# The eighth batch's right factor: two chunks scaled by ScalarE a batch ahead, their diagonals moved ahead of c11, and t1 cast earlier

## The diff under test

ScalarE scales chunks 0 and 1 of batch 7's right factor into `rtmp` at the end of its work on batch 5. VectorE adds their diagonals ahead of c11's two finishing operations, no longer behind t3's low part. VectorE still scales chunks 2 and 3. In ScalarE's batch 6, t1's cast moves from behind all four casts of the factor (and behind s4's) to between the second and the third, ahead of block b's evacuation.

```diff
--- before.py
+++ after.py
@@ -580,11 +580,14 @@
                 if n < B and b - 1 in FAST:
                     r_high(n, 0)
                     r_high(n, 1)
+                    x_high(b, "t1")
                     evacuate_block(b, "b", 2, 1, 1)
                     r_high(n, 2)
                     r_high(n, 3)
-                q_high(b, "s4")
-                x_high(b, "t1")
+                    q_high(b, "s4")
+                else:
+                    q_high(b, "s4")
+                    x_high(b, "t1")
                 q_high(b, "a22")
                 if n == B or b - 1 not in FAST:
                     evacuate_block(b, "b", 2, 1, 1)
@@ -606,6 +609,10 @@
                     q_high(n, "s2")
                     q_high(n, "s3")
                     q_high(n, "s1")
+                    for kc in range(RTMP):
+                        act.wait_ge(r_lo, (n + 1) * KC + kc + 1 - RTMP)
+                        nc.scalar.activation(rtmp[:, kc], w1s[:, kc], ACT.Copy,
+                                             scale=ys[:, ORDER[n + 1], kc:kc + 1]).then_inc(r_scaled, 1)
                     return
                 x_high(b, "t4")
                 if n in FAST:
@@ -713,6 +720,12 @@
                     scaled.then_inc(r_eyed, 1)
                     return
                 scaled.then_inc(r_scaled, 1)
+                r_eye(b, kc)
+
+            def r_eye(b, kc):
+
+                n = b * KC + kc
+                slot = rtmp[:, kc % RTMP]
                 dve.wait_ge(r_scaled, n - KC + 1)
                 blk = slot[:, kc * P:(kc + 1) * P]
                 nc.vector.scalar_tensor_tensor(blk, ident[:], dinv[:, ORDER[b], kc:kc + 1], blk, ALU.mult,
@@ -1000,10 +1013,18 @@
                 if b - 1 not in FAST:
                     x_low(b, "t2")
                     q_low(b, "s1")
+                if n < B and b - 1 in FAST:
+                    r_eye(n, 0)
+                    r_eye(n, 1)
                 finish_block(b, "c11", 1, "a", 0, 0)
                 x_low(b, "t3")
                 if n < B and b - 1 in FAST:
-                    r_build(n)
+                    r_low(n, 0)
+                    r_scale(n, 2)
+                    r_low(n, 1)
+                    r_scale(n, 3)
+                    r_low(n, 2)
+                    r_low(n, 3)
                     x_low(b, "t1")
                     q_low(b, "s4")
                 else:
```

## What the kernel has to compute

```python
# layer 0: a base matrix plus a low-rank part made from the condition
ae = layernorm(cond, ln_g, ln_b)
h = gelu(ae @ w1 + b1)
x_a, x_b = split(h @ w2 + b2)                 # each (b, 512, 8)
layer = base_layer + einsum('bdr,bkr->bdk', x_a, x_b)
x = x + (x + einsum('btc,bco->bto', x, layer))
# layer 1: a weight whose rows are scaled by the condition, columns normalised
ys = cond / sqrt(512)
d = rsqrt(einsum('bi,io->bo', ys * ys, weight * weight) + 1e-8)
x = x + einsum('bsi,io->bso', x * ys[:, None, :], weight) * d[:, None, :]
```

## Baseline

| | us |
|---|---|
| Median of 3 runs | 294.41 |
| Lowest, highest | 293.48, 294.57 |
| The profiled execution's own time | 293.39 |
| Its span in the profile | 291.7 |
| TensorE matmul busy | 285.8 (98%) |
| VectorE busy | 214.6 (74%) |
| ScalarE busy | 159.8 (55%) |
| GpSimd busy | 18.1 (6%) |

### Profiler output for the unedited kernel

How to read it: one execution, slowest core, us unless ns; L and a number is a source line. 1 busy time by engine, 2 the same in 40 slices (tenths; PEclk the granted TensorE clock), 3 DMA queues, 4 the chain that set the end, 5 groups by cost and what they waited for, 6 DMA issues and landing times.

```text
span 291.7 us, 3812 instructions
## 1 busy us (share of the span) xinstructions
PE 285.8 (98%) x1388; PEld 223.7 (77%) x1388; DVE 214.6 (74%) x329; ACT 159.8 (55%) x243; POOL 18.1 (6%) x35
## 2 busy tenths in 40 slices
PE   8999999999999999999999999999999999899995
PEld 8775566657688888888888888888888888688783
DVE  4988342237577899994699988766787988887982
ACT  4763141316373648774548865634784573853771
POOL 5000000000130202000202000020000000000000
PEclk9999999999999999999999999999999999999999
DMA  6998899987042311589412589201133151272015
GB/s 189 375 427 316 331 393 369 377 304 275 2 134 75 152 72 72 172 270 375 193 72 111 180 268 411 114 0 72 72 143 147 73 217 74 72 267 93 33 42 216
DMA packets 13409, 55.05 MB, mean 189 GB/s; under 512 B 1616, under 2 KB 1616, under 8 KB 11088
## 3 DMA queue, kind: packets, MB, share of 16 engines
q1 hardware_dynamic: 10800, 45.64, 41.8%
q10 hardware_dynamic: 2592, 9.18, 7.8%
HBM read 38.03 MB, written 16.78 MB: 188 GB/s over the span
## 4 chain that ended last, share of the span: by engine, by line
PE 94%; DVE 4%; ACT 1%; issue 0%; POOL 0%; ACTq 0%; POOLq 0%
PE tile L1284 31%; PE tile L1253 22%; PE tile L1102 12%; PE acc L1070 5%; PE aux L1138 5%; PE tile L1219 4%; PE tile L1085 3%; PE spare L1138 3%; PE acc L1138 3%; PE tile L1041 2%; PE aux L1124 1%; DVE rs L723 1%; DVE xs L826 1%; DVE rtmp L711 1%; PE aux L1048 1%; PE aux L1192 1%
## 5 line engine op out<-in xcount | busy, mean ns | idle before, releaser
L1284 PE MATMUL tile<-xs,qs 128*128 128x512 f32 x420 | 97.5, 390 | 0.8 <-DVE xs L826 0.8
L1284 PEld LDWEIGHTS tile<-xs,qs 128*128 128x128 f32 x420 | 78.5, 188 | 18.2 <-DVE xs L826 1.2
L1253 PE MATMUL tile<-xs,qs 128*128 128x512 f32 x288 | 68.2, 389 | 0.0
L1253 PEld LDWEIGHTS tile<-xs,qs 128*128 128x128 f32 x288 | 54.1, 188 | 11.2
L826 DVE TENSOR_TENSOR xs<-stream,xs 128x1024 fp32r<-128x1024 f32 x33 | 39.9, 1220 | 11.0 <-ACT xs L437 10.8
L723 DVE TENSOR_TENSOR rs<-rtmp,rs 128x512 fp32r<-128x512 f32 x32 | 22.0, 688 | 25.7 <-ACT rs L381 25.2
L381 ACT CAST rs<-rtmp 128x512 fp32r<-128x512 f32 x32 | 19.8, 621 | 38.3 <-PE tile L1102 24.2
L437 ACT CAST xs<-stream 128x1024 fp32r<-128x1024 f32 x33 | 34.3, 1049 | 4.3 <-ACT stream L492 1.9
L1102 PE MATMUL tile<-rs,w0s 128*128 128x512 f32 x144 | 34.7, 395 | 0.1
L1102 PEld LDWEIGHTS tile<-rs,w0s 128*128 128x128 f32 x144 | 26.5, 188 | 10.0 <-issue 4.2
L507 ACT ACTIVATE stream<-tile,dts 128x512 f32<-128x512 f32 x40 | 26.6, 687 | 11.5 <-PE tile L1284 11.1
(11 more groups left out here) (142 smaller groups left out, 253.8 us busy)
## 6 DMA issues: line engine op xcount, KB each, us to landing
stream<-in_w2u SPq DMA_DIRECT2D x13, 1024.0 KB, 8.1
stream<-in_xT SPq DMA_DIRECT2D x21, 512.0 KB, 5.3
out<-stream ACTq DMA_DIRECT2D x17, 512.0 KB, 2.7
out<-stream SPq DMA_DIRECT2D x14, 512.0 KB, 2.9
xr<-in_xT SPq DMA_DIRECT2D x11, 512.0 KB, 4.8
xr<-in_w2u SPq DMA_DIRECT2D x3, 1024.0 KB, 6.5
w1s<-in_w1n SPq DMA_DIRECT2D x4, 256.0 KB, 5.0
base<-in_wm SPq DMA_DIRECT2D x1, 1024.0 KB, 8.1
```

The costliest lines, as they stand in the source:

```text
L1253: last = nc.tensor.matmul(tiles[o][:], q_slot(b, cc)[:, u, cols], x_slot(b, (h, cc // 2))[:, v, cc % 2], start=cc == 0 and (u, v) == (0, 0 ...
L1284: last = nc.tensor.matmul(tiles[bank + m][:], q_slot(b, q)[:, u, cols], x_slot(b, x)[:, v, k], start=opens and k == 0 and (u, v) == (0, 0) ...
```

## Measured

The kernel now needs 0.64% less time.

| | before | after |
|---|---|---|
| Median of 21 runs, us | 293.99 | 292.07 |
| Lowest, highest, us | 293.31, 296.48 | 291.59, 294.45 |
| Profiled execution's own time, us | 293.39 | 292.16 |
| Its span, us | 291.7 | 290.4 |
| TensorE matmul busy, us | 285.8 | 285.7 |

The ratio after to before is 0.9936, with a 95% interval from 0.9924 to 0.9948: 1.9 us (0.64%) faster. The 21 runs of before hold the three that stood ahead of the prediction. Two of the 35 further runs of the kernel before that stand beside the experiments took 414 and 424 us, at a granted clock of 0.66, and are left out of the ratios.

A forecast was written before the change was run, and what follows sets the result against it. The prediction took TensorE to set the pace, stopped in batch 6 by VectorE's late low parts of the factor and t1. From 294.41 us it took 1.7 us (1.85 at most, 1.2 if only waits go): 292.7 us, range 291.9 to 294.1.

The forecast's parts named there:

- the 1.18 us of recorded waits: TensorE's stops in batch 6, 0.37 us for the factor and 0.81 us for t1; gain 1.2 us if only these go.
- the distance between where t1's step ended and where back-to-back steps would have brought it: End of t1's step on TensorE: 254.35 us against 252.50 us, 1.85 us lost, the most the change could win.
- refilling the array: TensorE's stops in batch 6: included in the 1.85 us lost, making it more than the 1.18 us of recorded waits.
- t1's low part: VectorE, batch 6: expected to end near 249.0 us instead of 251.3, ahead of TensorE's need.
- the factor's last low part: VectorE, batch 6, right factor of batch 7: expected near 247.8 us, ahead of TensorE's need.
- Two scalings of about 0.65 us: ScalarE's added operations: it idles 3.79 us before the factor's first cast, so they cost nothing at the end.
- The way to a slower kernel: Late scalings hold VectorE at the diagonals; c11's bank frees some 2 us late; about 295.2 us; chance of slower 0.05.

## Looking back

### Why the prediction was right

**The main cause.** TensorE sets the pace, and before the change its list of waits named, behind the start, only one place: in batch 6, first the right factor of batch 7 (0.37 us), then the low part of t1, an operand of the step behind the first chunk of batch 7's base product (0.81 us). VectorE built both in one row of work behind its finishing of the output block c11. The change shortened that row enough for TensorE to run through: from one fixed matmul ahead of the stop to the last one, 57.57 us became 55.74 us. That 1.83 us accounts for the measured gain of 1.9 us (293.99 to 292.07 us, ratio 0.9936, interval 0.9924 to 0.9948).

**The size of the gain.** The prediction did not take the 1.18 us of recorded waits (0.37 and 0.81) as the gain, but the distance between where t1's step ended and where back-to-back steps would have brought it: 1.85 us. Measured: 1.83 us. It then forecast 1.7 us, a value between 1.2 and 1.85 for which it gave no reason, from 294.41 to 292.7. The runs gave 1.9 us. The forecast time was 0.6 us too long: 0.4 us because its starting point was the median of three runs and 21 gave 293.99, 0.2 us by the gain.

The prediction put the 0.67 us between the recorded 1.18 and the 1.85 us down to refilling the array. The runs show that time lost around each stop, without showing what the array does in it. In the changed kernel with only t1's cast put back behind the factor's casts, one small stop stands by itself: the step's first weights were loaded at 249.81 us, and its first matmul started at that time too, where an undisturbed step loads 0.22 us ahead (249.97 and 250.19 us in the changed kernel). The step took 3.05 us for 2.72 us, 0.33 us lost, while the list of TensorE's waits showed none of it.

In the kernel before, the loss splits by the timelines of the weight loads and of TensorE:

```profile
248.55 0.53 PEld L1138 LDWEIGHTS aux<-rs,w0s 128*128 128x128 f32 x3 [0.79 <-DVE rs L723]
249.33 0.53 PEld L1138 LDWEIGHTS aux<-rs,w0s 128*128 128x128 f32 x3 [0.24 <-DVE rs L723]
...
251.33 2.59 PEld L1284 LDWEIGHTS tile<-xs,qs 128*128 128x128 f32 x12 [1.24 <-DVE xs L826]
```

```profile
250.13 0.40 PE L1124 MATMUL aux<-csq,amk 128*128 128x512 f32 x1
```

The same rank matmul in the changed kernel:

```profile
249.97 0.39 PE L1145 MATMUL aux<-csq,amk 128*128 128x512 f32 x1
```

From the start of the stretch to this matmul it is 19.62 us before (250.13 - 230.51) and 18.88 us after (249.97 - 231.09). So the factor cost 0.74 us for a recorded 0.37, and the loads had waited twice there, for the low parts of two chunks; the other 1.11 us of the 1.85 were lost at t1, for a recorded 0.81.

**The time line of VectorE.** t1's low part was forecast to end near 249.0 us and the factor's last low part near 247.8 us, on the clock of the kernel before. The changed kernel reached the start of the stretch 0.58 us later; with that taken off, they ended at 248.85 us (249.43) and at 247.72 us (248.30).

**What ScalarE paid.** Two scalings of about 0.65 us were forecast to cost nothing. They took 0.71 us each, 1.33 us together (237.52 to 238.85), and the first half of the evacuation of output block a, behind them, started at 238.76 us (238.18 us with the 0.58 us taken off) and not at 237.34 us. TensorE did not wait for it. The Trainium skill, in "ScalarE: Activation LUTs", section "What ACT_TABLE_LOAD costs", gives an ACTIVATE with immediate scale and bias 186 ns plus 0.833 ns an element, and 93 ns more for each operand that is a pointer to one value in a partition; for 512 elements and a pointer scale an estimate from it is 0.71 us, and the trace agrees (0.714 us on average).

**The way to a slower kernel.** The one that the prediction named was that the scalings come late and the diagonals hold up c11. They did not: the diagonals ran at 240.17 us in a gap, and c11's first half started at 240.70 us, which is 0.06 us later than before once the 0.58 us are taken off (240.06 before).

**Which part did it.** The prediction took the three parts together, and they do not add up. The early cast alone won 0.59 us, less than the 0.78 us for which VectorE had waited for that cast: it delayed the third cast of the factor, and TensorE waited 0.74 us for the factor in place of 0.37 us. Scaling and diagonals without the early cast won 1.52 us. The two sum to 2.11 us, more than the 1.83 us that were there: the gain ends where TensorE runs without a stop. Putting the diagonals back behind c11, with the rest of the change kept, cost 0.50 us. Moving the scaling to ScalarE was not needed for the gain: with VectorE scaling ahead of c11, and all else as changed, the stretch was 55.72 us, against 55.74 us. What that move bought is room (0.54 us ahead of the load that needs t1, against 0.15 us), not time. That it is enough to place the work ahead of c11 was not in the prediction, which counted the scalings as taken out of VectorE's row behind c11 and the diagonals as put into gaps; both are true, but only the place was needed.

### What to carry to other kernels

When one engine runs almost without a gap, the value of a change at its one stop is the distance from where its work ended to where back-to-back work would have ended, and no more; the recorded idle time was a third short of it here (1.18 against 1.83 us). For a producer that is late, first look for gaps earlier in its own row: here the same work placed ahead of c11 gained as much as the work given to another engine, though it left less room. Moving one cast ahead of others can move part of a stop from one consumer to another (0.37 us became 0.74 us at the factor), so check both consumers behind it.

### What the runs showed of the hardware

A stop of TensorE can be missing from its matmul rows and its list of waits. With the diagonals put back, two stops that cost 0.23 and 0.25 us left no idle time on the matmuls, but 0.38 and 0.37 us on the weight loads; with t1's cast put back the load was idle 0.42 us and 0.33 us was lost. So a list of waits without a stop does not show that there is none. The Trainium skill, in "Perfetto Trace Analysis", section "Identifying the Most-Contended Engine", calls matmul busy time a bad measure and sends the reader to the busy share of the weight loads; the traces agree: matmul busy was 98% of the span before and after, while the share of the loads was 77% in both, so here not even that total shows the gain, and only the idle time ahead of single loads does.

The head of an execution moves by more than this change is worth. The chains of waits of two of the kernels differ in their first 9 us, where both do the same. This is the one with t1's cast put back:

```profile
4.41 1.22 PE tile L1062 x10
...
5.79 1.44 PE tile L1062 x12
```

And the one with VectorE scaling early:

```profile
4.72 2.33 PE tile L1058 x10
...
7.28 2.01 PE tile L1058 x12
```

Ten small matmuls took 1.22 us in one and 2.33 us in the other, and the next twelve 1.44 and 2.01 us, at a granted clock shown as 1.00 in both. Both kernels had begun alike: their first twelve such matmuls took 2.93 us, 0.24 us each. So the ten ran at that first pace still in the second trace (0.23 us each) and at twice the pace in the first (0.12 us each): what differs is when the faster pace sets in. In the second trace TensorE had waited 0.15 us for VectorE just ahead, at 4.12 us; in the changed kernel the ten took 2.04 us with no such wait, so the wait alone does not explain it. Why the faster pace came later was not settled.

By the start of the stretch the second was 2.05 us behind (232.60 against 230.55 us), and its profiled time was 293.65 us against 291.95 us, although its stretch was 0.33 us shorter. Small changes far behind such a head are best compared from a fixed matmul on.
